# Side jobs of 32-row tiles among the value matmuls of a decoder layer, with a new timetable

**Trace summary.** The page is one execution under the profiler, slowest core; times in us unless marked ns, Lnnn a source line. Parts: engine busy times, 40 slices in busy tenths (PEclk is TensorE's granted clock), DMA queues, the critical chain, the costliest instruction groups (busy, mean ns, idle before and its releaser), DMA issues.

```text
span 511.3 us, 11138 instructions
## 1 busy us (share of the span) xinstructions
PE 430.5 (84%) x4427; PEld 240.2 (47%) x4428; DVE 355.4 (70%) x748; ACT 259.2 (51%) x460; POOL 113.1 (22%) x115
## 2 busy tenths in 40 slices
PE   5547499999999999999999999658999999952461
PEld 2311275357673466743776558546333433412231
DVE  1849789788987889877899150254456766759794
ACT  1401145865457754569545884102876766721332
POOL 3233133031130321303213000025005344311001
PEclk9657599999999999999999999757899999985555
DMA  5597820000000000000000000000000000000001
GB/s 127 145 202 179 195 86 3 2 2 3 2 3 1 3 3 1 3 1 1 2 3 3 1 1 3 1 1 1 8 1 2 14 8 8 15 1 1 0 0 41
DMA packets 10986, 13.75 MB, mean 27 GB/s; under 512 B 4892, under 2 KB 8573, under 8 KB 10365
## 3 DMA queue, kind: packets, MB, share of 16 engines
q1 hardware_dynamic: 10941, 13.11, 10.9%
HBM read 10.91 MB, written 2.20 MB: 26 GB/s over the span
## 4 chain that ended last, share of the span: by engine, by line
PE 75%; DVE 13%; issue 5%; POOL 2%; ACT 2%; DMA 1%; POOLq 0%; SPq 0%; DVEq 0%; ACTq 0%
PE ps L1708 13%; PE ps L1552 11%; PE ps L1671 11%; PE ps L1679 9%; PE ps L1795 7%; PE ps L1805 6%; PE ps L1676 3%; DVE half_max L1163 2%; PE ps L1561 2%; PE ps L1568 2%; DVE x_den_rec L1438 1%; PE ps L1518 1%; PE ps L1764 1%; POOL q_rows L782 1%; PE ps L1639 1%
## 5 line engine op out<-in xcount | busy, mean ns | idle before, releaser
L940 ACT ACTIVATE probs<-ps 128x512 f32<-128x512 f32 x256 | 138.0, 599 | 84.6 <-PE ps L1679 44.3
L1189 DVE TENSOR_REDUCE half_max<-ps 128x1 f32<-128x512 f32 x224 | 140.0, 682 | 16.2 <-PE ps L1552 15.0
L1552 PE MATMUL ps<-k_rows,q_rows 120*64 120x512 bf16 (+1 forms) x350 | 95.5, 405 | 3.2 <-DVE half_max L1163 3.0
L838 POOL TENSOR_TENSOR q_blk<-q_wide,dmask 128x512 f32<-128x512 f32 x32 | 40.8, 1275 | 173.0 <-ACT q_wide L922 156.1
L1671 PE MATMUL ps<-q_blk,pe_win 128*64 128x64 f32 x1472 | 74.4, 225 | 0.0
L1671 PEld LDWEIGHTS ps<-q_blk,pe_win 128*64 128x64 f32 x1472 | 67.3, 138 | 10.4 <-issue 2.5
L1708 PE MATMUL ps<-probs,v_ext 128*32 128x192 f32 (+3 forms) x960 | 72.2, 402 | 0.0
L1679 PE MATMUL ps<-q_rows,k_rows 120*128 120x64 bf16 (+7 forms) x376 | 65.5, 280 | 0.0
L1384 DVE TENSOR_TENSOR p_sum<-p_sum,xp 128x2048 f32<-128x2048 f32 x19 | 44.1, 2321 | 16.5 <-ACT xp L988 16.5
L1552 PEld LDWEIGHTS ps<-k_rows,q_rows 120*64 120x64 bf16 (+1 forms) x350 | 27.6, 106 | 36.9 <-DVE half_max L1189 15.7
L1679 PEld LDWEIGHTS ps<-q_rows,k_rows 120*128 120x128 bf16 x376 | 30.7, 100 | 26.7 <-ACT probs L940 12.4
(11 more groups left out here) (194 smaller groups left out, 515.4 us busy)
## 6 DMA issues: line engine op xcount, KB each, us to landing
k_rows<-k_parts_d SPq DMA_DIRECT2D x12, 216.2 KB
q_rows<-q_parts_d SPq DMA_DIRECT2D x4, 576.0 KB
k_rows<-in_onehot_dram SPq DMA_DIRECT2D x4, 432.4 KB
k_parts_d<-k_part SPq DMA_DIRECT2D x3, 288.2 KB, 3.1
cx<-in_ctx_dram SPq DMA_DIRECT2D x18, 48.0 KB, 1.8
q_parts_d<-q_part SPq DMA_DIRECT2D x3, 256.0 KB, 3.0
w_ffn<-in_w_ffn_dram SPq DMA_DIRECT2D x1, 768.0 KB, 5.2
xT<-in_xT_dram SPq DMA_DIRECT2D x1, 512.0 KB
```

What stands on the lines that cost most here:

```text
L838: pool.tensor_tensor(dst, src, mask, ALU.mult).then_inc(wide_used, 1)
L940: act.activation(probs[:, T % NBUF, c * 512:(c + 1) * 512], ps[:, SCORE_BANKS[n % len(SCORE_BANKS)], :], ACT.Exp).then_inc(scores_used, 1)
L1189: dve.tensor_reduce(half_max[:, u, c:c + 1], src, AX.X, ALU.max).then_inc(side_used, 1)
L1552: mm = pe.matmul(out[a:a + n, :], qr(hg, u // NT, u % NT * P + a, n), kr(hg, u // NT, c * 512, 512), start=True, stop=True)
```

**Timings so far.**

| what | before |
|---|---|
| median time | 513.92 us |
| the profiled execution | 513.2 us, span 511.3 us, granted clock 0.878 on average |
| TensorE busy, 72 to 300 us | 227.71 us of 228, granted clock 1.00 |
| VectorE busy, 72 to 300 us | 184.44 us |
| ScalarE busy, 72 to 300 us | 144.26 us |
| share of the chain of waits, whole span | PE 75%, DVE 13%, issue 5% |

**Reference program.**

```python
qh = qh / math.sqrt(d)
scores = einsum('bhid,bhjd->bhij', qh, kh)
rel = clip(pos[None, :] - pos[:, None], -K, K) + K          # K = 64
bias_r = einsum('bhid,rd->bhir', qh, rel_pe)
bias = take_along_axis(bias_r, rel, axis=-1)
attn = softmax(scores + bias, axis=-1)
out = einsum('bhij,bhjd->bhid', attn, vh)
...
x = layernorm(x + attention(x)); x = layernorm(x + cross_attention(ctx, x)); x = layernorm(x + ffn(x))
```

**Patch.** The timetable keeps, for every main matmul, the width of its tiles (64 for bias terms, 32 for values, 0 for untiled) in place of true or false. A side job inside tiled work takes the width of the main matmuls ahead of it: two matmuls of 64 rows among bias terms as before, four of 32 rows among values. The comparison `tiled != m[0]` in the timetable, unchanged as text, now also finds a difference between bias terms and values and charges `NS_TURN` (92 ns) there, so the jobs are placed anew.

```diff
--- before.py
+++ after.py
@@ -46,6 +46,7 @@
 G = 4
 NG = H // G
 NPART = 3
+QUARTER = 32
 HALF = P // 2
 NH = S // HALF
 CROWS = NPART * NH
@@ -245,9 +246,9 @@
                 order = chunk_order(tile)
                 for p in slot_plan(J, c)[x]:
                     n = p[5] * (B16 if p[2] == "near" else 1)
-                    out.append((p[2] == "bias", tile, order.index(p[0]), NS_BIAS if p[2] == "bias" else max(NS_LEAST, n * NS_COLUMN)))
+                    out.append((HALF if p[2] == "bias" else 0, tile, order.index(p[0]), NS_BIAS if p[2] == "bias" else max(NS_LEAST, n * NS_COLUMN)))
             else:
-                out.append((True, tile, -1, G * value_plan(J, c)[x][2] * NS_COLUMN))
+                out.append((QUARTER, tile, -1, G * value_plan(J, c)[x][2] * NS_COLUMN))
     return out
 
 
@@ -282,7 +283,7 @@
     needs[0] = LEAD
     chunks, ready_chunks, in_tiles = 0, [], []
     pe = scalar = vector = 0.0
-    tiled = False
+    tiled = 0
     exp_end, free, copied = {}, [0.0] * len(side), {}
     k, turns, values_in, nat_from, rows_at = 0, [], {}, 0, 0.0
 
@@ -314,12 +315,12 @@
                         break
                     if tiled and m[0] and start > pe:
                         break
-                in_tiles.append(tiled and m[0] and job[0] != "rows")
-                if in_tiles[-1]:
+                in_tiles.append(tiled if m[0] and tiled and job[0] != "rows" else P)
+                if in_tiles[-1] < P:
                     pe += NS_SPLIT
                 elif tiled:
                     pe += NS_TURN
-                    tiled = False
+                    tiled = 0
                 if job[0] == "rows" and job[2] == 0:
                     vector += NS_CONST
                 pe = max(pe, ready) + ns
@@ -1605,7 +1606,7 @@
                         taken, count = EMPTIED[k - len(SIDE)]
                         other = wide_ready if JOBS[k - len(SIDE)][0] == "query" else side_taken
                         pe.wait_ge(other if taken else side_used, count)
-                    n = HALF if IN_TILES[k] else P
+                    n = IN_TILES[k]
                     if kind == "max":
                         mm = max_job(side_bank(k), hg, u, c, n)
                     elif kind == "bias":
```

**Forecast.** The prediction took TensorE to bound the attention. 17 gaps at 0.25 us gave 4.2 us, discounted to 3.7, with no net effect from the new placement; it forecast 510.2 us, range 506.5 to 514.5.

**Outcome.** Faster: a run takes 0.79% less time than it did.

| what | before | after |
|---|---|---|
| median time | 513.21 us (7 runs, 511.66 to 514.13) | 508.55 us (7 runs, 507.95 to 510.68) |
| ratio to before | | 0.9921, 95% interval 0.9899 to 0.9944 |
| the profiled execution | 513.2 us, span 511.3 us | 508.12 us, span 506.2 us |
| TensorE / VectorE / ScalarE busy, 72 to 300 us | 227.71 / 184.44 / 144.26 us | 227.49 / 186.07 / 147.15 us |

The change makes the kernel 4.7 us faster, 0.8%. TensorE is still busy nearly all the time in the stretch of the attention (idle for 0.51 of 228 us, before 0.29); the stretch has become shorter.

The account below looks back on a forecast made before the run.

Parts of the forecast that it names:

- TensorE sets the pace in the attention.: From about 72 to 300 us, TensorE is busy for 227.7 of 228 us and waits run from matmul to matmul.
- A job between values costs 0.25 us more than among bias terms because its width differs.: A 64-row maximum job costs 0.47 us between 32-row value pieces, 0.22 between 64-row bias groups; four 32-row matmuls should take 0.22.
- 17 gaps are worth 4.2 us, of which 3.7 would be seen.: Between 72 and 300 us, 17 value gaps with a job save 0.25 us each, 4.2 us, taken as 3.7.
- The discount: From 4.2 to 3.7 us: one bias job saves less, and four weight loads may cost a few hundredths each.
- The new placement has no net effect, with one or two microseconds of scatter.: Jobs moved by the 92 ns turn charge may fill more or fewer gaps; no net effect, one or two microseconds either way.
- What TensorE saves comes off the end one for one.: Time that TensorE saves in the stretch from about 72 to 300 us should come off the kernel's end.
- The way to a slower kernel, jobs that wait for VectorE,: Moved jobs wait about 0.3 us in some twenty places, ending near 516 us; slower by over 0.5% had chance 0.11.

**Why the prediction was right in direction and mechanism, and what it mis-sized.**

The kernel became 0.8% faster, 513.21 to 508.55 us, where 510.2 was forecast from a median of 513.92, that is 4.7 us where 3.7 was forecast. The main cause is the width: with the old placement kept and only the 17 side jobs between value matmuls cut into four matmuls of 32 rows in place of two of 64, the kernel took 507.47 us against 513.25 before. With the new placement alone, all jobs still 64 rows wide, it took 512.83, no difference.

- **TensorE sets the pace in the attention.** Right. It stays busy for 227.5 of 228 us, and the stretch from the value matmuls of the second tile to the closing matmuls of the attention became 3.95 us shorter.
- **A job between values costs 0.25 us more than among bias terms because its width differs.** Right, by three comparisons. Over that stretch the width alone saves 4.30 us in 17 gaps, 0.253 each. The change against the same placement at 64 rows saves 249.82 - 244.27 = 5.55 us in 22 gaps, 0.252 each. Giving 32 rows to the jobs in 78 gaps between bias groups of 64 costs 19.41 us, 0.249 each. The last one is what tells a border of widths from the merit of a narrow tile.
- **17 gaps are worth 4.2 us, of which 3.7 would be seen.** The discount is the mis-sized term of the sum. It held that a bias job of eight short matmuls saves less and that four weight loads cost more than two. Neither showed: a bias job between values saved 0.25 us as well (1.38 to 1.13 us), and a maximum job between values costs 0.22 us, as at 64 rows among bias terms. The prediction also counted one gap with a bias job; there are two. The undiscounted 4.2 is what the width alone brought there, 4.30.
- **The new placement has no net effect, with one or two microseconds of scatter.** Right in the sum, but it is a sum of two. In the attention the placement costs: 1.60 us with jobs of 64 rows, for it puts jobs into more gaps between values, and 0.35 us with matched widths (244.27 against 243.92 us), of which 0.22 is idle time of TensorE. Behind the attention, the four profiled executions with the new placement need 184.3 to 184.4 us to the end, the two with the old one 185.9 and 186.3. Whether the placement brings this about is not shown: the clock gave back its 1.5 us at different places in them.
- **What TensorE saves comes off the end one for one.** This was taken for granted and isn't exact. The 5.1 us between the profiled spans are 4.30 from the width, less 0.35 for the placement, less 0.46 that was lost ahead of the stretch, and 1.61 more from behind the attention. There TensorE's granted clock rose two microseconds earlier in the projection of the latents (0.57 against 0.50 over the second two microseconds of it), so that the first eight matmuls took 3.22 in place of 3.78 us and the next pair 1.02 in place of 1.64; another 0.3 us came from a clock that fell later in the closing matmuls. So the gain of 4.7 is not the side jobs' alone, and the forecast time lies as near as it does in part by luck: the discount of 0.5 was nearly made up by the placement's cost of 0.35, and without the clock the gain would have been near 3.5 us (5.1 less 1.6). Thirteen runs of the unchanged kernel spread from 511.25 to 514.03 us, wider than this 1.6. Why the clock moved when it did was not tried.
- **The way to a slower kernel, jobs that wait for VectorE,** hardly occurred: VectorE's busy time went from 184.4 to 186.1 us of 228, and TensorE's idle time from 0.29 to 0.51 us, not the 6 us of twenty waits. Most of it is two waits of 0.18 us each for queries that VectorE prepares; one of them, in the timeline after the change:

```profile
185.51 0.29 PE L1562 MATMUL ps<-k_rows,q_rows 120*128 120x129 bf16 x2 [0.18 <-DVE q_rows L1227]
```

The Trainium skill, "TensorEngine Tiling (Array Packing)", Key Properties, says that a change of tiling mode, unlike a change of tile, drains the array. The traces agree in that each border between column widths of 64 and 32 costs about 0.12 us; they show the time and not the draining.

**What to carry to other kernels.**

Where small matmuls are slipped between those of another kind, cut them to the column width of their neighbours; a border of widths costs about 0.12 us whichever way it is crossed, and the work itself costs the same in two groups or four. Read the price from the start of one group to the start of the next, with and without the guest, and count the places; here 17 places at 0.25 us gave 4.25, and with the placement kept the stretch became 4.30 us shorter. Then set marks that both programs pass and compare stretch by stretch, since a median also carries what the clock does in code that nobody changed.

**What the runs showed of the hardware.**

- A change of column width between 64 and 32 costs TensorE 0.25 us there and back at the full clock, in 17, 22 and 78 places alike. A change of type between f32 and bf16, or of rows between 120 and 128, shows no cost of that size: a bf16 job of 120 rows between f32 bias groups of 128 rows takes 0.22 us for 512 columns when its width fits, and 512 columns at 2.4 GHz are 0.21 us.
- Matmuls in four column groups overlap down to short ones: eight of 129 columns gave way after 0.12 us, 15 ns each, and 2 x 129 columns at 2.4 GHz are 0.11 us. The Trainium skill, "TensorEngine Tiling (Array Packing)", Instruction Overhead, gives each matmul about 60 cycles of overhead, so that one of a single column takes as long as one of 60. Added to both matmuls of a column group it would make 0.16 us (an estimate from that page's figure: 2 x (129 + 60) columns at 2.4 GHz); the traces have 0.12.
- The granted clock falls to 0.50 around the closing matmuls of the attention in every profiled execution, from 0.4 us before their start to 1.2 us behind it, and rises again in the latents' projection, from 2.4 to 5.3 us after its start. Between the profiled executions before and after the change this was worth about 1.4 of the 1.6 us behind the attention.
